# Attention output normalised in transposed layout by way of DRAM, with the next batch's projections first

## The diff under test

The jobs `out` and `sT` are gone. `ps_o` is copied to `o_sb` as before and stored to DRAM as it is, transposed; from there SyncE fetches the sums of eight heads as a half of `sT`, and the denominators spread over 128 partitions. VectorE inverts them, they go to DRAM and come back broadcast over each head's 16 rows (`spread`), and GpSimd multiplies (`join`). `wo` reads that `sT`, adds to the input rows in place and writes `rows`, not `resid`. The next batch's `xT`, `kv`, `q` and `vT` stand first in a batch, `wo` of the batch before later. There are four probability buffers in place of three. SyncE's program of a batch is laid out by steps.

```diff
-OUT_STEPS = 2, 6
-ST_STEPS = 3, 5, 9, 11
-WO_STEPS = 4, 7, 10, 12
-XT_STEPS = 13, 15, 16, 17
-KV_STEPS = 19, 21
-VT_STEP = 22
-Q_STEPS = 23, 24, 25, 27
+XT_STEPS = 6, 7, 9, 11
+KV_STEPS = 13, 15
+VT_STEP = 21
+Q_STEPS = 17, 19, 36, 40
+WO_STEPS = 23, 26, 29, 33
...
-SUMSQ_STEP = 3
-RMS_STEP = 7
-SCALE_STEPS = [8, 9, 14, 16]
-PART_STEPS = [22, 23, 25, 26, 27, 30]
+SUMSQ_STEP = 0
+RMS_STEP = 4
+SCALE_STEPS = [5, 6, 9, 11]
+PART_STEPS = [15, 17, 19, 21, 38, 42]
+O_STEPS = 5, 13, 17, 25, 29, 37, 41, 49
+FETCH_STEPS = 27, 34, 42, 49
+RECIP_STEPS = 30, 37, 45, 52
+JOIN_STEPS = 33, 40, 48, 55
...
-LN_STEP = 13
-NORM_STEP = 18
-AMAX_STEP = 21
+LN_STEP = 35
+NORM_STEP = 38
+AMAX_STEP = 42
...
-        prob = sb("prob", [P, 3, NKV, CHUNK])
+        prob = sb("prob", [P, PROBS, NKV, CHUNK])
...
+            def store_o(b, i):
+                u, c = divmod(i, 2)
+                sp.wait_ge(o_read, b * 8 + i + 1)
+                sp.dma_start(o_scr[b, u, :, c * CHUNK:(c + 1) * CHUNK], o_sb[:, c]).then_inc(o_out[c], 16)
+
+            def fetch(b, i):
...
+                if k:
+                    sp.wait_ge(joined, k)
+                if b:
+                    sp.wait_ge(full["wo"], (b - 1) * 4 + 2 * c + 2)
+                sp.wait_ge(o_out[c], (b * 4 + 2 * h + 2) * 16)
+                src = o_scr[b, 2 * h:2 * h + 2].rearrange("u (j r) n -> u j r n", r=VW)
+                sp.dma_start(denom[:, k % 2], src[:, :, DH, cols].rearrange("u j (b t) -> u j b t", t=NKV * 8)).then_inc(denom_in, 16)
+                sp.dma_start(sT[:, h, cols], src[:, :, 0:DH, cols]).then_inc(sT_in, 16)
+
+            def spread_inverse(b, i):
...
+                sp.wait_ge(inverted, k + 1)
+                sp.dma_start(inv_scr[b, i].rearrange("h (b t) -> (h b) t", t=NKV * 8), denom_inv[:, k % 2]).then_inc(inv_out, 16)
+                sp.wait_ge(inv_out, (k + 1) * 16)
+                sp.dma_start(spread[:, :], inv_scr[b, i].unsqueeze(1).broadcast_to([2 * NKV, DH, CHUNK])).then_inc(spread_in, 16)
...
+                for n in range(STEPS):
+                    if n == 0:
+                        if not first:
+                            sp.wait_ge(scores, b * STEPS * NKV)
+                        load_q(1, b)
+                    if at := due(O_STEPS, n, b, last):
+                        store_o(*at)
+                    if at := due(FETCH_STEPS, n, b, last):
+                        fetch(*at)
+                    if at := due(RECIP_STEPS, n, b, last):
+                        spread_inverse(*at)
+                    if n % UNIT_STEPS == MAX_STEP + 2 and n // UNIT_STEPS < UNITS - 1:
+                        load_max(n // UNIT_STEPS + 1, b)
...
+                        if n == PART_STEPS[1] + 2:
+                            store_parts(0, b + 1)
+                            load_k(b + 1, 1 - par)
+                        if n == PART_STEPS[3] + 2:
+                            store_parts(1, b + 1)
+                        if n == 2 * UNIT_STEPS:
+                            sp.wait_ge(scores, (b * STEPS + 2 * UNIT_STEPS) * NKV)
+                            load_q(0, b + 1)
+                        if n == PART_STEPS[5] + 2:
+                            store_parts(2, b + 1)
+                        if n == 3 * UNIT_STEPS + MAX_STEP + 2:
+                            load_max(0, b + 1)
...
+            store_o(NB - 1, 7)
+            fetch(NB - 1, 3)
+            spread_inverse(NB - 1, 3)
...
                 elif kind == "wo":
-                    wait_read(pe, "sT", i, b)
+                    pe.wait_ge(joined, b * 4 + 3 + i // 2)
...
-            job("out", 7, b, 1, ("wo", 1, b))
             pe.wait_ge(bank_read, NB * UNITS * NMB)
-            for i in (2, 3):
-                job("sT", i, b, 1, None, banks_a[i])
-            for i in (2, 3):
-                job("wo", i, b, 1, None, banks_b[i - 2], True)
+            for i in range(4):
+                job("wo", i, b, 1, None, banks_b[i])
...
-                act.activation(o_sb[:, :], ps_o[:, :], ACT.Copy).then_inc(o_read, 1)
+                act.activation(o_sb[:, c], ps_o[:, :], ACT.Copy).then_inc(o_read, 1)
...
-                    dve.scalar_tensor_tensor(out=resid[:, 2 * i:2 * i + 2], in0=rows[:, b, 2 * i:2 * i + 2], scalar=2.0,
+                    dve.scalar_tensor_tensor(out=rows[:, b, 2 * i:2 * i + 2], in0=rows[:, b, 2 * i:2 * i + 2], scalar=2.0,
...
+            def invert(b, i):
...
+                dve.reciprocal(denom_inv[:, k % 2], denom[:, k % 2]).then_inc(inverted, 1)
...
+            def join(b, i):
...
+                pool.wait_ge(sT_in, (k + 1) * 16)
+                pool.wait_ge(spread_in, (k + 1) * 16)
+                pool.tensor_tensor(sT[:, h, cols], sT[:, h, cols], spread[:, :], ALU.mult).then_inc(joined, 1)
```

More of the change, by code:

```diff
@@ L34 @@
 STEPS = UNITS * UNIT_STEPS
+PROBS = 4
+assert UNIT_STEPS % 2 == 0 and STEPS % PROBS == 0
 def step_of(n):
@@ L84 @@
 STEP_ROOM = 384
[L85 to L86 removed]
+PE_ROOM = {"xT": 60, "kv": 180, "q": 180, "vT": 60, "wo": 180}
+DVE_ROOM = {"kv": 160, "q": 160, "wo": 400}
 MAX_STEP = 8
[L90 to L96 removed]
+XT_STEPS = 6, 7, 9, 11
[3 more added lines that the diff above has]
+WO_STEPS = 23, 26, 29, 33
 JOBS = {}
@@ L124, with due @@
     put(_s, "q", _i, 1)
-SUMSQ_STEP = 3
-RMS_STEP = 7
-SCALE_STEPS = [8, 9, 14, 16]
-PART_STEPS = [22, 23, 25, 26, 27, 30]
+SUMSQ_STEP = 0
[6 more added lines that the diff above has]
+JOIN_STEPS = 33, 40, 48, 55
+def due(steps, n, b, last):
+    for i, s in enumerate(steps):
+        if s == n:
+            return b, i
+        if s == n + STEPS and b:
+            return b - 1, i
+    return None
 FIRST_JOBS = [("xT", 0), ("xT", 1), ("xT", 2), ("xT", 3), ("kv", 0), ("kv", 1), ("q", 0), ("q", 1), ("vT", 0),
               ("q", 2), ("q", 3)]
-LAST_STEPS = 43, 44, 45, 46
-LAST_JOBS = ("sT", 0), ("wo", 0), ("sT", 1), ("wo", 1)
 W_LOADS = 6 * HALVES + 1
 BUILT, INITS = 3, 2
-LN_STEP = 13
-NORM_STEP = 18
-AMAX_STEP = 21
+LN_STEP = 35
+NORM_STEP = 38
+AMAX_STEP = 42
 LAST_MAX = max(JOBS)
 assert JOBS[LAST_MAX][0] == "max" and LAST_MAX + 2 < STEPS
-NJOB = {"xT": 4, "kv": 2, "q": 4, "vT": 1, "max": UNITS, "out": 2 * UNITS, "sT": 4, "wo": 4}
+NJOB = {"xT": 4, "kv": 2, "q": 4, "vT": 1, "max": UNITS, "wo": 4}
 def banks_at(n, first=False):
@@ L177, in jobs_of @@
                 found[n] = kind, i, b + of, of & 1
-        if last and n in LAST_STEPS:
-            assert n not in found
-            found[n] = *LAST_JOBS[LAST_STEPS.index(n)], b, 0
     return found
@@ L237, in attention_ffn @@
         masked = sb("masked", [P, 2, NKV, P], BF16)
-        prob = sb("prob", [P, 3, NKV, CHUNK])
+        prob = sb("prob", [P, PROBS, NKV, CHUNK])
         w8_sb = prob[:, 0].bitcast(I32).rearrange("p (h n) w -> p h (n w)", h=HALVES)
[L240 to L244, removed]
+        o_sb = sb("o_sb", [P, 2, CHUNK])
+        sT = sb("sT", [P, HALVES, SEQ])
+        denom = sb("denom", [P, 2, NKV * 8])
+        denom_inv = sb("denom_inv", [P, 2, NKV * 8])
+        spread = sb("spread", [P, CHUNK])
         stats = sb("stats", [P, TILES, 6])
@@ L264, in attention_ffn @@
         z_shift = [sb(f"z_shift{p}", [P, TILES]) for p in range(2)]
-        z = [s_sb, resid]
+        z = [prob[:, p].rearrange("p j (t d) -> p (j t) d", d=DM) for p in range(2)]
         ps_t = ctx.enter_context(nc.psum_tensor("ps_t", [P, RING, CHUNK], F32))
@@ L319, in attention_ffn @@
         o_read = sem("o_read")
-        denom = sem("denom")
+        o_out = [sem(f"o_out{c}") for c in range(2)]
+        sT_in = sem("sT_in")
+        denom_in = sem("denom_in")
+        inverted = sem("inverted")
+        inv_out = sem("inv_out")
+        spread_in = sem("spread_in")
+        joined = sem("joined")
         stats_done = sem("stats_done")
@@ new lines, in spread_inverse @@
+            def spread_inverse(b, i):
+                k = b * 4 + i
+                sp.wait_ge(inverted, k + 1)
+                sp.dma_start(inv_scr[b, i].rearrange("h (b t) -> (h b) t", t=NKV * 8), denom_inv[:, k % 2]).then_inc(inv_out, 16)
+                sp.wait_ge(inv_out, (k + 1) * 16)
+                sp.dma_start(spread[:, :], inv_scr[b, i].unsqueeze(1).broadcast_to([2 * NKV, DH, CHUNK])).then_inc(spread_in, 16)
+            def batch(b, par, prior, first, last):
+                for n in range(STEPS):
[11 more added lines that the diff above has]
+                        load_max(n // UNIT_STEPS + 1, b)
+                    if first and n == 11:
+                        load_x(range(2, NB // 2), x_in)
+                    if first and n == 23:
+                        load_x(range(NB // 2, NB), x_in)
+                    if not last:
+                        if n == PART_STEPS[1] + 2:
[10 more added lines that the diff above has]
+                            load_max(0, b + 1)
@@ L509, in job @@
                                         max_parts[:, :, :].rearrange("p s n -> p (s n)"), ident_bf[:, :])
[L510 to L522, removed]
                 elif kind == "wo":
```

(40 more changed lines are left out.)

60 lines of the change are left out of this document (15 added, 45 removed).

## The computation

```python
# _L0_attn_ref: 16 heads, 4 KV heads, head width 16
xn = x * lax.rsqrt(mean(x * x, -1) + EPS) * norm_w
q, k, v = xn @ w_q, xn @ w_k, xn @ w_v      # by heads
q = q * rf; k = k * rf                      # rotary factor
scores = einsum('brknd,bkmd->brknm', q5, k) / scale
p = softmax(where(causal, scores, -inf))
s = einsum('brknm,bkmd->brknd', p, v)       # back to (b, n, 256)
return x + s @ w_o
# reference
x = layernorm(x + attn(x))
x = layernorm(x + ffn(x))    # int8 rows, one scale for all of x
```

## The kernel as it stood

| | us |
|---|---|
| median of 3 runs | 1321.42 (1316.32 to 1322.9) |
| the profiled execution: its time, its span | 1317.25, 1315.5 |
| TensorE (PE) busy | 1151.6 (88%) |
| VectorE (DVE) busy | 1049.1 (80%) |
| ScalarE (ACT) busy | 915.5 (70%) |
| GpSimd (POOL) busy | 418.1 (32%) |
| busy in 375 to 525 us: PE, DVE, ACT, POOL | 142.62, 124.28, 111.33, 47.47 |
| busy in 525 to 675 us: PE, DVE, ACT, POOL | 142.70, 126.98, 109.48, 49.31 |

### Its profile

How to read it: one execution, slowest core, us unless ns; L and a number is a source line. 1 busy time by engine, 2 the same in 40 slices (tenths; PEclk the granted TensorE clock), 3 DMA queues, 4 the chain that set the end, 5 groups by cost and what they waited for, 6 DMA issues and landing times.

```text
span 1315.5 us, 23418 instructions
## 1 busy us (share of the span) xinstructions
PE 1151.6 (88%) x7460; PEld 503.6 (38%) x7460; DVE 1049.1 (80%) x3829; ACT 915.5 (70%) x2138; POOL 418.1 (32%) x628
## 2 busy tenths in 40 slices
PE   5599979998999989998999899998999899985552
PEld 2123423543344334542354334433444344323441
DVE  5688769886988868887988698887888798933895
ACT  4057757785778758686778577876878576874785
POOL 2013522243222512352234322251235212111774
PEclk9579989998999989998999899998999899998676
DMA  3732642106030513024210503051302430000133
GB/s 109 147 50 65 182 81 35 17 10 101 26 51 1 96 39 50 2 44 91 37 15 14 96 27 50 1 102 34 50 2 62 74 43 8 2 2 0 37 108 112
DMA packets 44250, 68.23 MB, mean 52 GB/s; under 512 B 8672, under 2 KB 25824, under 8 KB 44128
## 3 DMA queue, kind: packets, MB, share of 16 engines
q1 hardware_dynamic: 44128, 66.74, 25.9%
HBM read 41.81 MB, written 24.12 MB: 50 GB/s over the span
## 4 chain that ended last, share of the span: by engine, by line
PE 57%; DMA 11%; DVE 10%; POOL 7%; issue 6%; ACT 6%; SPq 2%; POOLq 0%; ACTq 0%; DVEq 0%
PE ps_o L583 17%; PE ps_t L565 15%; PE ps_m L551 15%; DMA qst<-scratch 7%; DVE maxes L927 4%; PE ps_j L527 4%; ACT prob L749 3%; DMA scratch<-parts 3%; DVE masked L933 2%; PE ps_j L494 2%; POOL rest L1100 2%; POOL parts L1106 2%; PE ps_j L514 2%; POOL prob L1144 1%; SPq L404 1%
## 5 line engine op out<-in xcount | busy, mean ns | idle before, releaser
L749 ACT ACTIVATE prob<-ps_t 128x512 f32<-128x512 f32 (+3 forms) x1536 | 686.3, 496 | 300.0 <-PE ps_t L565 297.8
L927 DVE TENSOR_REDUCE maxes<-ps_m 128x1 f32<-128x512 f32 (+3 forms) x1152 | 627.7, 568 | 80.2 <-PE ps_m L551 74.2
L551 PE MATMUL ps_m<-kst,qst 96*128 96x512 bf16 (+3 forms) x1536 | 459.1, 340 | 69.5 <-DMA qst<-scratch 63.0
L565 PE MATMUL ps_t<-qst,kst 99*128 99x512 bf16 (+3 forms) x1536 | 486.3, 333 | 3.3 <-DMA qst<-max_rows 1.5
L1144 POOL TENSOR_SCALAR_AFFINE_SELECT prob<-prob 128x512 f32<-128x512 f32 x256 | 162.6, 635 | 640.0 <-ACT prob L749 640.0
L583 PE MATMUL ps_o<-prob,vst 128*32 128x512 f32 (+3 forms) x3072 | 333.8, 507 | 3.8 <-ACT o_sb L758 2.5
L933 DVE CUSTOM_DVE_ANT_0 masked<-ps_m,causal 128x128 bf16<-128x128 f32 x1024 | 266.3, 282 | 73.9 <-PE ps_m L551 72.6
L551 PEld LDWEIGHTS ps_m<-kst,qst 96*128 96x128 bf16 x1536 | 143.2, 99 | 331.0 <-issue 138.4
L565 PEld LDWEIGHTS ps_t<-qst,kst 99*128 99x128 bf16 x1536 | 149.1, 99 | 190.0 <-ACT prob L749 117.9
L583 PEld LDWEIGHTS ps_o<-prob,vst 128*32 128x32 f32 x3072 | 62.1, 109 | 130.0 <-issue 78.5
L933 DVE DVE_READ_ACCUMULATOR2_ANT maxes<- 128x1 f32 x1024 | 85.0, 83 | 0.0
(11 more groups left out here) (124 smaller groups left out, 893.7 us busy)
## 6 DMA issues: line engine op xcount, KB each, us to landing
qst<-scratch SPq DMA_DIRECT2D x90, 256.0 KB, 8.3
scratch<-parts SPq DMA_DIRECT2D x15, 768.0 KB, 3.4
rows<-in_L_attn_x_dram SPq DMA_DIRECT2D x8, 1024.0 KB, 8.5
kst<-scratch SPq DMA_DIRECT2D x48, 128.0 KB, 4.2
out_dram<-s_sb SPq DMA_DIRECT2D x4, 1024.0 KB, 4.5
out_dram<-resid SPq DMA_DIRECT2D x4, 1024.0 KB, 4.5
scratch<-parts SPq DMA_DIRECT2D x10, 384.0 KB, 3.5
qst<-scratch SPq DMA_DIRECT2D x12, 128.0 KB, 5.8
```

The source lines that it names most:

```text
L551: last = pe.matmul(ps_m[:, g, n * length:(n + 1) * length], qst[u // 2][0:KROWS, NKV * (u % 2) + j, qt * P:(qt + 1) * P], kst[par][0:KROWS ...
L565: pe.matmul(ps_t[:, i % RING, q0:CHUNK], kst[par][:, head, kt * P:(kt + 1) * P], qst[u // 2][:, NKV * (u % 2) + head, c * CHUNK + q0:(c + ...
L749: act.activation(prob[:, n % 3, head, q0:CHUNK], ps_t[:, i % RING, q0:CHUNK], ACT.Exp, scale=DH ** -0.5).then_inc(exped, 1)
L927: last = dve.tensor_reduce(table[:, :, 1 if diag else 0:(1 if diag else 0) + 1], view[:, :, 0:free_keys], AX.X, ALU.max)
```

## A guess before measuring

TensorE was taken to bound the steady attention stretch, busy about 143 of 150 us. The sum was 1321 - 56 (transposes) - 40 (queries) + 10 (end) + 16 (maxima) = 1251 us, leaned to 1245 us, between 1205 and 1300.

## Timing with the edit

The edit cost 6.8% of the run time.

The changed kernel takes 1410.3 us (median of 4 runs, 1407.85 to 1415.15) against 1321.84 us: a ratio of 1.0683, 95% interval 1.0641 to 1.0724. It is slower by 88 us. The profiled execution has a span of 1409.3 us.

What follows compares the result with a forecast made beforehand.

Steps and rivals of the forecast that it cites:

- the term of 16 us: Loads of the row maxima at steps 34 and 46, behind the spreading in the DMA queue: 1 us late twice a batch.
- The prediction's own way to a slower time: Queue waits hold maxima and queries back 10 us or more at two unit boundaries a batch: about 1420 us; slower 0.09.
- The wait for the queries: TensorE's idle wait for the stacked queries, 47 us besides the start: earlier projections were to remove 40 us.
- The transposes: Transposes of the output (38.4 us) and normalised sums (18.0 us) go, saving 56 us, all in TensorE's stream.
- The fourth probability buffer: Loosens the steps, the reason given for leaning from the sum of 1251 us to 1245 us.
- The longer end: Last half chunk goes through DRAM at the end, four transfers in a row against short transposes: about 10 us added.
- GpSimd's products: GpSimd's multiplications of the sums by the inverses were to stay off the path, adding no time.
- The residual in place: Adding the residual in place was to stay off the path, adding no time.

## Afterwards

### Why the prediction was wrong

The prediction forecast 1245 us, 77 us less; the kernel took 1410 us, 88 us more.

**Main cause: late loads of the row maxima.** The change puts the new DMAs into the one queue that SyncE issues in order. At steps 34 and 46 of a batch's 48, a fetch and a spreading, each waiting for another engine, stand ahead of the three small loads that the scores of the next unit, a quarter of a batch, need. The loads go out about 5 us after their data are ready, where it was 0.03 us, and TensorE's wait for them grows from 1.5 to 70.7 us. Moving the new DMAs behind these loads, with the reciprocals and products that belong to them, brought the changed kernel from 1410.3 to 1307.8 us; holding the same loads back in the kernel before, with nothing else changed, took it from 1322.3 to 1426.0 us. Both ways it is 102 to 104 us.

**The step that failed.** The prediction saw this queue and both steps, but put the delay at 1 us for each place, 16 us in all, without working it out; it named the spreading for both places, and at step 34 it is a fetch. It looked at how long the loads take and how little they cost so far, and did not follow each awaited event to when it happens. The fetch at step 34 waits for the output product of step 33, and two issues of 0.6 us follow it. The spreading at step 46 waits for a reciprocal that VectorE makes only at the end of its step 45, for the landing of a store (1.40 us), and for one more issue. In the middle batches the loads go out 5.1 and 5.7 us late, and TensorE waits 3.5 to 3.9 and 4.9 to 5.4 us for them. So the term of 16 us measured 102 us.

The prediction's own way to a slower time, at about 1420 us, named this mechanism, and its number is near the 1410 us by luck: it held the loads back by 10 us or more and not by 5, kept the stall of the queries, which went, and took the full 56 us for the transposes.

**The clock enlarged the mistake.** Each wait of 3 to 6.6 us went with 6.8 or 10.2 us at 1.2 GHz, twice a batch in the first seven batches; in the kernel before with its loads held back, 64 us of waiting came to 104 us of time. The prediction had no term for it. How much of the difference is the clock's own was not tested apart.

**The wait for the queries was undersized.** The prediction counted 40 us of TensorE's wait for the stacked queries as gone. Feeding the kernel before with queries one batch old, which takes most of this wait away and leaves the work as it is, gave 52 us. In the changed kernel the wait is gone from the trace, as the prediction said, except that in the first batch a wait of 9.8 us for the denominators stands in its place.

**The transposes were oversized.** The prediction held TensorE to be saturated, at 143 busy us of 150, and charged the transposes their busy time, 56 us. (The kernel has 128 of the second kind, not 120; that is 1 us.) With three quarters of them left out, for which that price gives 42 us, the kernel before gained 20 us, and 15 us once it no longer waited for the queries. Busy time is a union of overlapping instructions: 68 transposes of 272 ns each, 18.5 us end to end, count as 10.2 us. Nor did the busy share fall with the work: the changed kernel with the new DMAs behind the loads of the maxima has 384 TensorE instructions fewer than the kernel before, and its TensorE is busy for 714.94 us from 225 to 975 us, against 713.36 us:

```profile
225.00:975.00 750.00, 713.36 (x4781) 309.86 (x4778) 631.82 (x2384) 551.16 (x1333) 240.85 (x370) 0.97 0.25 43
```

That row is of the kernel before. The Trainium skill, in Perfetto Trace Analysis, section Identifying the Most-Contended Engine, says that the matmul busy share is not a good measure of how close a kernel is to the peak of TensorE, its roofline, and advises the share of the weight loads, among others. The traces agree on the first point: the matmuls are busy for 95% of this stretch, and more than half of the busy time of the transposes that were left out was not gained. The weight loads (PEld) are busy for 309.86 of 750 us, 41%; no run here tests that share as a measure.

**A term was missing: the order of the side work.** The prediction had no price for moving side jobs to other steps. With the way back from DRAM (fetch, reciprocals, spreading, products) left out, the changed kernel took 1290.2 us in the new order and 1260.3 us with its jobs in the old one, 30 us. Eleven microseconds came back when the second half of the query projection left the last unit of a batch. But moving the output products earlier as well cost 14 us, with a new wait for GpSimd at one step, and in the kernel before a move of most projections by one step, with the last output product 16 steps later, spent all that it gave. Which neighbours of a job make it dear is not settled here; that the last unit must stay free of side work is not shown to be the rule.

**The fourth probability buffer** was to give the 6 us between the sum of 1251 us and the forecast. With three buffers the changed kernel takes 1407.9 us, so it gave nothing there.

**What was right.** The longer end: 134.7 us from the start of the last exponential to the end of the span against 123.1 us, 11.6 us where 10 were estimated. GpSimd's products and the traffic by way of DRAM cost nothing in the steady batches once the maxima go first: a batch takes 138.0 us with them and 138.2 us without. The residual in place was not tested by itself.

**The sum, corrected:** 1321 - 52 (queries) - 15 to 20 (transposes, three quarters tested) + 30 (order) + 18 (way back, with the end and the first batch) + 102 (maxima) = 1399 to 1404 us, against 1410 us measured. The last three terms are steps from one measured kernel to the next (1260.3, 1290.2, 1307.8, 1410.3 us), so what is open lies ahead of them: the kernel in the old order without the way back takes 1260.3 us, 6 to 11 us above 1321 less the first two terms. Why is not shown. Beside the kernel before with both gains taken together (1254.9 us), most of the difference is in the first batch, 139.9 us against 134.4 us.

### What to carry to other kernels

For a DMA queue that is issued in order, write down for each new transfer the event it waits for and when that happens, and see which urgent small load stands behind it. Put the loads that a next stage needs at once ahead of everything that waits for another engine.

Find the few microseconds in which TensorE is idle before counting what it does: loading the queries in two halves, with GpSimd's two steps of splitting them in the other order and no job moved, gave 54 us, more than leaving out three quarters of the transposes (20 us). Test a job's price by leaving it out, since the busy time of pipelined matmuls was not what its removal gave.

### What the runs showed that was not expected

A wait of 3 to 7 us costs more than itself: the granted clock falls to 0.50 for 6.8 or 10.2 us around it, and taking 66 us of waits away (70.7 to 4.9 us) gave 102 us. Shorter gaps can do it too: with the output products moved early, two gaps of 1.7 and 1.4 us less than 1 us apart went with 6.8 us at 0.50.

Loading 256 KB for eight heads as two loads of 128 KB for four each removed a wait of 6.2 us a batch, though the same bytes move; the only other edit, made in the same run and not tested apart, took a GpSimd subtraction of 1.16 us out of the way.
